# The seventh batch's message in front of the last batch's head split on VectorE

## The diff under test

In the turn LAST the steps S.rest, R.slot, R.copy and T.send are listed directly behind R.pos, and C.q, H.0, C.qt, C.s0 and C.s1 behind them. On VectorE, R.slot then stands in front of C.q, H.0 and C.qt; on ScalarE, R.copy stands in front of H.0, C.qt, C.s0 and C.s1. GpSimd has of these steps only S.rest and T.send, and TensorE has neither of R.slot, R.copy nor C.q, so the order on these two engines stays as it was. No instruction is added or left out.

```diff
-        LAST = """R.ln1 C.qv R.ln2 R.tr R.logit R.route R.pos C.q S.rest H.0 C.qt R.slot C.s0 C.s1 R.copy T.send C.p0
+        LAST = """R.ln1 C.qv R.ln2 R.tr R.logit R.route R.pos S.rest R.slot R.copy T.send C.q H.0 C.qt C.s0 C.s1 C.p0
                   C.s2 H.1 C.p1 C.s3 C.p2 C.p3 C.den C.spread H.2 C.out0 C.out1 C.square""".split()
```

## The program it belongs to

```python
x = layernorm(x + L0_attn(x)); x = layernorm(x + L0_ffn(x))
# second layer, attention (16 query heads, 4 value heads of 16)
Q = rmsnorm((x @ Wq) by heads); V = (x @ Wv) by heads; K = rmsnorm(V)
y = softmax(Q K^T) V
x = layernorm(x + rmsnorm(y @ Wo))
# second layer, experts
scores = sigmoid(x @ w_gate); topk = top_k(scores, 6); w = scores[topk] / sum
pos = cumsum(one_hot(topk), axis=0)[topk] - 1; valid = pos < 128
x_disp[e, pos] = x                          # scatter of token rows to slots
out_r = (silu(x_disp @ up_g) * (x_disp @ up_v)) @ w_down
x = layernorm(x + shared(x) + sum_k w_k * valid * out_r[e, pos])
```

## Where the time went without the edit

| what | us |
|---|---|
| median of 3 runs (lowest, highest) | 681.02 (679.64, 685.35) |
| the profiled execution: its own time | 686.05 |
| the profiled execution: its span | 684.2 |
| TensorE matmul busy | 570.2 (83%) |
| VectorE busy | 461.9 (68%) |
| GpSimd busy | 322.0 (47%) |
| ScalarE busy | 255.4 (37%) |

### Its profile

How to read it: one execution, slowest core, us unless ns; L and a number is a source line. 1 busy time by engine, 2 the same in 40 slices (tenths; PEclk the granted TensorE clock), 3 DMA queues, 4 the chain that set the end, 5 groups by cost and what they waited for, 6 DMA issues and landing times.

```text
span 684.2 us, 10978 instructions
## 1 busy us (share of the span) xinstructions
PE 570.2 (83%) x3594; PEld 420.0 (61%) x3594; DVE 461.9 (68%) x1400; ACT 255.4 (37%) x510; POOL 322.0 (47%) x378
## 2 busy tenths in 40 slices
PE   2646887999999999999999999888665889999593
PEld 1324666766866865865866866765323568887362
DVE  3773863875897897897797798655644445555286
ACT  2221511453552552552562561352262435553000
POOL 1902501402502762661671671674765246677483
PEclk9575999999999999999999999989878799999797
DMA  9999940000000020020020020020924445632892
GB/s 333 375 296 338 385 147 0 1 1 1 0 1 1 10 92 0 6 93 0 0 98 0 0 86 3 1 67 26 352 71 139 140 141 185 192 112 101 328 378 77
DMA packets 45271, 78.29 MB, mean 114 GB/s; under 512 B 3941, under 2 KB 35723, under 8 KB 44720
## 3 DMA queue, kind: packets, MB, share of 16 engines
q1 hardware_dynamic: 34976, 55.56, 23.9%
q0 software_dynamic: 7104, 16.98, 7.1%
q10 hardware_dynamic: 3152, 5.26, 2.2%
HBM read 37.09 MB, written 43.98 MB: 118 GB/s over the span
## 4 chain that ended last, share of the span: by engine, by line
PE 51%; DVE 22%; issue 8%; POOL 6%; ACT 6%; DMA 4%; DVEq 0%; POOLq 0%; ACTq 0%
PE ps L683 7%; PE ps L755 6%; PE ps L766 4%; PE ps L834 4%; PE ps L969 4%; PE ps L929 3%; PE ps L945 3%; PE ps L728 3%; PE ps L823 2%; DVE KT L1243 2%; PE ps L782 2%; PE ps L993 2%; PE ps L791 2%; ACT store_c L514 2%; POOL xdisp L1630 2%
## 5 line engine op out<-in xcount | busy, mean ns | idle before, releaser
L1630 POOL DMA_INDIRECT xdisp<-send,slots x84 | 87.0, 1036 | 27.1 <-issue 27.1
L1641 POOL DMA_INDIRECT routed<-mix_gy,mix_where x64 | 62.8, 981 | 41.4 <-issue 29.2
L514 ACT ACTIVATE store_c<-ps 128x1024 f32<-128x1024 f32 x64 | 61.3, 1026 | 56.1 <-PE ps L823 55.9
L766 PE MATMUL ps<-w_sb,hT 128*128 128x256 f32 x256 | 61.9, 392 | 2.2 <-DVE hT L1191 2.2
L755 PE MATMUL ps<-x1hi,w13hi 128*128 128x256 f32 x256 | 60.3, 317 | 3.2 <-DVE hT L1191 3.1
L1566 POOL TENSOR_TENSOR rstdA<-mvA,ln_eps 128x2 f32<-128x2 f32 x8 | 1.6, 196 | 130.0 <-DVE mvA L1099 130.0
L766 PEld LDWEIGHTS ps<-w_sb,hT 128*128 128x128 f32 x256 | 48.1, 195 | 14.9 <-issue 5.0
L683 PE MATMUL ps<-xT,win 128*128 128x256 f32 (+1 forms) x192 | 53.7, 428 | 4.0 <-DMA win<-in_w_in 1.4
L1591 POOL TENSOR_TENSOR rs<-rs,mhalf 128x20 f32<-128x20 f32 x16 | 56.6, 3554 | 0.6
L755 PE MATMUL ps<-x1lo,w13hi 128*128 128x256 f32 x256 | 51.9, 285 | 0.0
L755 PE MATMUL ps<-x1hi,w13lo 128*128 128x256 f32 x256 | 51.7, 284 | 0.0
(11 more groups left out here) (237 smaller groups left out, 1292.4 us busy)
## 6 DMA issues: line engine op xcount, KB each, us to landing
routed<-send SPq DMA_DIRECT2D x1, 12288.0 KB, 78.1
mix_wex<-routed SPq DMA_DIRECT2D x7, 1536.0 KB, 9.1
xdisp<-send SPq DMA_DIRECT2D x1, 8832.0 KB, 45.8
mix_gx<-xdisp SPq DMA_DIRECT2D x16, 552.0 KB, 4.2
mix_wex<-in_wexp SPq DMA_DIRECT2D x1, 6144.0 KB, 19.8
xtok<-in_x SPq DMA_DIRECT2D x1, 2048.0 KB, 18.2
w13raw<-in_w SPq DMA_DIRECT2D x2, 1024.0 KB, 20.9
out<-mix_lnE ACTq DMA_DIRECT2D x8, 256.0 KB, 2.1
```

The source lines that it names most:

```text
L514: nc.scalar.activation(prob[n % 2][:, 2 * p:2 * p + 2, :], ps[:, 3 + 2 * p:5 + 2 * p, :], ACT.Exp)\
L766: last = mm(halves(bank[1])[:, t, :], hT[:, h, t * P:(t + 1) * P], w2_sb[:, h, :], start=h == 0, stop=h == HT - 1)
L1630: Gp.indirect_dma_start(out=xdisp, out_offset=bass.IndirectOffsetOnAxis(ap=to[:, t, k:k + 1], axis=0), in_=row[:, t, :], in_offset=None, b ...
L1641: Gp.indirect_dma_start(out=routed, out_offset=bass.IndirectOffsetOnAxis(ap=where[:, j, i:i + 1], axis=0), in_=gy[:, j % YBUF, i, :], in_o ...
```

## A guess before measuring

The later of send and attention was taken to bound the experts' start: about 0.1 us later than before, plus 0.2 us for the late layernorm, giving 681.3 us, with a range of 678.8 to 684.2 us.

## Measured

The kernel now needs 0.56% more time.

| kernel | median us | lowest to highest | executions |
|---|---|---|---|
| before | 680.67 | 677.58 to 686.69 | 20 |
| changed | 685.04 | 683.43 to 687.33 | 20 |

The ratio is 1.0056, with a 95% interval of 1.0037 to 1.0074: slower by 3.8 us (680.67 x 0.0056), 2.5 to 5.0 us by the interval; the medians lie 4.4 us apart. Of the 20 executions of the kernel before, 16 are shorter than the shortest of the changed kernel (683.43 us), and four (684.4 to 686.69 us) lie in the changed kernel's range. The profiled execution of the changed kernel took 684.67 us with a span of 682.9 us, close to its median.

The account below looks back on a forecast made before the run.

Parts of the forecast that it names:

- The send starts about 3.0 us earlier and not 11: Turn LAST, GpSimd: busy with S.rest until 502.09 us, so the slots arrive about 3.0 us earlier, near 523.2 us.
- The attention of the last batch pays 3.9 us: VectorE and TensorE: the head split starts 3.9 us later, little is given back, and attention ends near 526.3 us.
- The experts begin at the later of the two chains: Experts' first transposes: the later of slots (523.2 us) and attention (526.3 us), against 526.25 us before.
- 0.2 us more for the late layernorm: Last batch's layernorm: ends 3.9 us later, about when TensorE wants its rows; 0.2 us added.
- a change of about 0.1 us: Experts' start: 526.3 against 526.25 us, a change of about 0.1 us.
- The strongest slower case: Attention and first expert group: TensorE's lower clock and late layernorm show some 4 us, 685 us; over 1% slower: 0.05.
- a tie of two chains: Experts' first transposes: send and attention meet there; attention, ending near 526.3 us, replaces the slots' 526.25 us.

Follow-up runs that it names:

- the second trace of before: The kernel before, run once more with no edit, for another trace: 680.31 us, ratio 1.0008; the traced execution took 679.6 us.

## Review

### Why the prediction was wrong

The kernel became slower by 3.8 us (0.56%, interval 0.37 to 0.74%), 685.04 us against a forecast of 681.3 us and a range up to 684.2 us. The main cause, as far as the runs show it, is TensorE's clock in the first expert groups, behind the change, and not the path that the change moves. Against a trace of the kernel before that took 679.6 us, the changed kernel lost 3.2 us there: 9.20 against 7.64 us from the last batch's routing to the first dense matmuls, and 84.57 against 82.94 us from there to the last dense one, with the same 32 matmuls of the group behind the routing at 1.94 against 1.08 us. With the same change and five useless matmuls in two of TensorE's waits in that stretch, both lengths came back to 7.65 and 82.95 us, and the kernel took 682.87 us (ratio to the kernel before 1.0012, 0.9981 to 1.0042, where it was 1.0056). The kernel before with the same five took 679.68 us (0.9983), so that 2 to 3 us of the distance remain, most of them in the tail by the traces.

Another 2.0 us were lost in the tail, from the last dense matmul to the end (49.94 against 47.94 us), and their cause stays open. The first sums there ran at the low clock in both kernels (2.93 and 2.86 us), so that this clock alone is not the difference. With seven more useless matmuls in the wait ahead of the tail the changed kernel took 680.59 us, the time of the kernel before (ratio 1.0002, 0.9975 to 1.0029), but the kernel before, which has the same low clock there, was not given them.

Point by point:

- The send starts about 3.0 us earlier and not 11, because GpSimd is still sending the sixth batch: right. It started 3.2 us earlier, 13.06 against 16.25 us behind the seventh batch's first routing matmul.
- The attention of the last batch pays 3.9 us and gets little of it back: right. The split began 4.2 us later, and the attention ended 4.2 us later than in the trace of the kernel before that the forecast was read from (5.9 us later than in the 679.6 us trace).
- The experts begin at the later of the two chains, about 0.1 us later than before, with 0.2 us more for the late layernorm: right to 0.2 us. Their first transposes came at 37.52 instead of 37.34 us, and the last batch's rows, though TensorE waited 1.59 us for its layernorm, were transposed no later than before (44.18 against 44.37 and 44.77 us).
- "a change of about 0.1 us" carried over to the end: this step failed. The sum stopped at the experts' start and took all that follows as unchanged, with no term for it. In the traces the changed kernel is 0.6 us ahead of a 679.6 us execution of the kernel before at the last batch's routing, and from there loses 1.6 us up to the first dense matmuls and 1.6 us in the expert groups, both at the lower clock, and 2.0 us in the tail.
- The strongest slower case, a lower clock of TensorE after its idle time ahead of the turning, 685 us: the agent was named and the time met, but in the wrong place. The low clock was there in the attention (granted 0.50 from 495 to 510 us, against 0.68 in the second trace of before), yet the experts started only 0.2 us later than before. The cost came in the expert groups and the tail, and the late layernorm did not hold them. That its 685 us is the measured time is luck.

How the clock there may depend on the change is not shown. In the 679.6 us trace of the kernel before, TensorE idled 5.54 us for the slots, ran the transposes and the first group at the low clock (32 matmuls in 1.94 us), and was at the high clock behind the last batch's routing (1.08 us). The slow first group was not free: the last batch's layernorm had been done since 525.54 us, and TensorE came to its transposes at 531.86 us, 0.6 us later from the seventh batch's first routing matmul than in the changed kernel. The changed kernel has no such wait. It runs the first group at the high clock (1.08 us), then waits 1.59, 0.69 and 2.19 us between small pieces, and is granted the low clock just when the groups are limited by TensorE (1.94 us for the third). The Trainium skill, TensorE: Matmul & The Clock Gate, section What's actually happening, says that the throttled state is the default and that activity releases it; the runs agree as far as they go, in that useless activity in the waits brought the quick groups back. But the pattern of waits does not account for every trace: the first trace of the kernel before, at 686.05 us, had the low clock in both places behind a wait of 3.87 us, and the changed kernel without the message's gate operations had it in both (1.81 and 1.94 us) with no such wait. What the fillings show is that the clock in these stretches costs what is lost there, and not why the new order is granted the lower one in them.

There is a second finding on the changed order, which the forecast had only as a tie of two chains: the attention has no slack left ahead of the experts. With the twelve gate operations of the message left out of VectorE's way the time was 680.43 us, and with them done twice 688.05 us, while the experts' start moved 3.1 us forward and 3.2 us back.

Open remains why moving only ScalarE's copy, which started the experts 1.7 us earlier, gave 676.8 to 679.3 us in three executions and 683.3 to 685.2 us in seven, what lengthens the tail, and whether the kernel before would gain as well from useless matmuls in the wait ahead of it.

### What to carry to other kernels

A sum of waits up to the next meeting point is a forecast of that point, not of the end: where an engine with a variable clock becomes the limit behind it, ask in which stretch the old idle time put the low clock, and whether the new order may move it to where it counts. Before trading a wait for none, compare two traces of the kernel before, a shorter and a longer execution, and see whether they differ by the same thing. Useless matmuls in short waits can buy the clock back, but only where they fit: at about one and a half times the wait's length (3.60 us in 2.2 and 4.46 us in 2.9 us) they overran by 3 us here, and the time stayed at 686.16 us.

### What the runs showed of the hardware

The executions of one unchanged kernel spread from 677.59 to 688.52 us on one chip, and its two traces differ by 3.1 us between the last batch's routing and the end of the expert groups (93.65 against 90.58 us) at the same work. With two waits of TensorE filled to fit, ten executions of the kernel before spread from 678.42 to 681.45 us, where 25 unfilled ones on that chip spread from 677.81 to 685.70 us.

In the tail the additions of VectorE and GpSimd can fall into two patterns. The changed kernel, timeline of VectorE, then the second trace of before:

```profile
651.62 1.71 DVE L1487 TENSOR_TENSOR mix_lnE_in<-mix_lnE_in,mix_half 128x512 f32<-128x512 f32 x1
655.86 1.52 DVE L1487 TENSOR_TENSOR mix_lnE_in<-mix_lnE_in,mix_half 128x512 f32<-128x512 f32 x1
```

```profile
648.06 0.83 DVE L1487 TENSOR_TENSOR mix_lnE_in<-mix_lnE_in,mix_half 128x512 f32<-128x512 f32 x1
652.29 0.69 DVE L1487 TENSOR_TENSOR mix_lnE_in<-mix_lnE_in,mix_half 128x512 f32<-128x512 f32 x1
```

The same addition takes 1.71 us where it starts 0.1 us behind one of GpSimd's (651.52 us, 1.27 us long), and 0.69 us where it starts first (652.29 us in the other trace, where GpSimd's starts at 652.47 us and takes 1.65 us). The Trainium skill, SBUF — State Buffer, section Who interferes with whom, says that a VectorE instruction with two inputs in SBUF contends with a GpSimd instruction that reads SBUF, and that the order of issue decides which of the two blocks; the trace agrees, as 1.71 us is the 1.17 us left of GpSimd's addition and 0.54 us more. Seven such additions took VectorE 8.15 to 8.19 us in five of the traces, with tails of 49.55 to 49.94 us, and 6.02 to 6.49 us in four, with tails of 47.72 to 48.26 us; in all nine the first sums began at the low clock (1.22 us for two matmuls). Both kinds occur with either order of the kernel, so the pattern goes with the 2.0 us of the tail, and what sets it was not tested.
